# W applied before the gather: a second table of weighted rows in a two-layer graph kernel

**Trace summary.** How to read it: one execution, slowest core, us unless ns; L and a number is a source line. 1 busy time by engine, 2 the same in 40 slices (tenths; PEclk the granted TensorE clock), 3 DMA queues, 4 the chain that set the end, 5 groups by cost and what they waited for, 6 DMA issues and landing times.

```text
span 2108.5 us, 23714 instructions
## 1 busy us (share of the span) xinstructions
PE 1254.5 (59%) x4601; PEld 956.7 (45%) x4601; DVE 1369.6 (65%) x2248; ACT 657.4 (31%) x1478; POOL 1206.6 (57%) x1299
## 2 busy tenths in 40 slices
PE   0113544545444454544445105999999999999996
PEld 0001322323222232323233104878888888888885
DVE  8577576767767666776767552676656566566665
ACT  0001144434444444444444301222222222222222
POOL 0004777777777777777777557777777775000000
DMA  6573444444343434434343424555555555333332
GB/s 113 168 310 118 146 147 129 118 117 136 104 132 106 129 109 126 126 112 134 104 132 102 153 49 108 146 144 142 145 152 144 144 142 135 103 96 94 97 106 61
DMA packets 218853, 267.62 MB, mean 127 GB/s; under 512 B 145801, under 2 KB 151398, under 8 KB 218491
## 3 DMA queue, kind: packets, MB, share of 16 engines
q1 hardware_dynamic: 120207, 152.42, 24.6%
q0 software_dynamic: 42336, 51.61, 11.3%
q10 hardware_dynamic: 56148, 61.95, 8.8%
HBM read 157.71 MB, written 110.79 MB: 127 GB/s over the span
## 4 chain that ended last, share of the span: by engine, by line
POOL 26%; issue 19%; DVE 17%; PE 15%; DMA 9%; ACTq 7%; ACT 3%; another core or an unknown queue 3%; DVEq 1%; SPq 0%; POOLq 0%
POOL ring L632 20%; DMA ring<-edge_pairs,pair_idx 6%; POOL delta_table L636 5%; PE wide L1031 5%; PE p_feat L1021 5%; ACTq L856 4%; PE p_rows L995 3%; DVE feats L1265 3%; ACTq L857 3%; PE wide L988 2%; DVE xsum L1283 1%; DMA edge_rows<-ring 1%; DVE pair_tile L1292 1%; DVE K L1120 1%
## 5 line engine op out<-in xcount | busy, mean ns | idle before, releaser
L632 POOL DMA_INDIRECT ring<-edge_pairs,pair_idx x392 | 379.1, 967 | 177.8 <-issue 110.0
L636 POOL DMA_INDIRECT delta_table<-ring,row_idx x392 | 392.5, 1001 | 133.4 <-issue 111.2
L632 POOL DMA_INDIRECT ring<-x_table,dst_idx x392 | 373.7, 953 | 147.5 <-issue 115.2
L1031 PE MATMUL wide<-w_t,pair_tile 64*128 64x64 f32 x1568 | 385.1, 424 | 52.0 <-ACT pair_tile L863 52.0
L1021 PE MATMUL p_feat<-pair_tile 128*64 128x128 f32 x1568 | 385.2, 427 | 36.2 <-DVE pair_tile L1471 35.8
L1031 PEld LDWEIGHTS wide<-w_t,pair_tile 64*128 64x128 f32 x1568 | 348.6, 325 | 119.7 <-ACT pair_tile L863 70.4
L988 PE MATMUL wide<-feats,w 96*128 96x512 f32 x196 | 203.3, 1141 | 276.2 <-DVE feats L1270 276.2
L1021 PEld LDWEIGHTS p_feat<-pair_tile 128*64 128x64 f32 x1568 | 307.1, 223 | 60.7 <-DVE pair_tile L1471 38.7
L863 ACT ACTIVATE pair_tile<-p_feat 64x512 f32<-64x512 f32 x196 | 115.2, 588 | 644.6 <-PE p_feat L1021 625.1
L763 ACT ACTIVATE wide<-pair_tile,xneg 128x64 f32<-128x64 f32 x720 | 178.4, 299 | 258.6 <-DVE xneg L1285 252.6
L981 PE MATMUL p_feat<-ident,ring 128*32 128x128 f32 x392 | 101.0, 414 | 237.9 <-DVE ring L1246 237.8
(11 more groups left out here) (240 smaller groups left out, 1361.3 us busy)
## 6 DMA issues: line engine op xcount, KB each, us to landing
delta_table<-c_tile SPq DMA_DIRECT2D x49, 512.0 KB, 2.7
pair_tile<-delta_table SPq DMA_DIRECT2D x49, 512.0 KB, 5.4
x_table<-pair_tile ACTq DMA_DIRECT2D x49, 512.0 KB, 5.6
pair_tile<-x_table SPq DMA_DIRECT2D x49, 512.0 KB
pair_tile<-in_x SPq DMA_DIRECT2D x48, 512.0 KB, 4.1
pair_tile<-edge_rows SPq DMA_DIRECT2D x496, 32.5 KB
edge_rows<-ring POOLq DMA_DIRECT2D x49, 260.0 KB
out<-c_tile ACTq DMA_DIRECT2D x24, 512.0 KB
```

The source lines that it names most:

```text
L632: pool.indirect_dma_start(out=target, out_offset=None, in_=table, in_offset=bass.IndirectOffsetOnAxis(ap=at, axis=0)).then_inc(ready, 16)
L636: pool.indirect_dma_start(out=table, in_=source, in_offset=None, out_offset=bass.IndirectOffsetOnAxis(ap=at, axis=0), bounds_check=top, oo ...
L1031: ins = pe.matmul(gp[:, c, :], aggr[:, c * P:(c + 1) * P], w_t[:], start=True, stop=True)
```

**Timings so far.**

- median of 3 runs: 2112.0 us
- profiled execution's own time: 2110.83 us
- its span: 2108.5 us
- last scatter of the first loop: 1192 us
- first gather of `x1_table`: 1231 us
- PE busy: 1254.5 us (59%)
- DVE busy: 1369.6 us (65%)
- ACT busy: 657.4 us (31%)
- POOL busy: 1206.6 us (57%)
- DVE busy in 1900 to 2000 us: 62.0 us
- DMA engines, mean share 1300 to 1700 us / 1800 to 2000 us: 0.56 / 0.35
- TensorE clock granted: 1.00 throughout

**Computes.**

```python
seg_sum  = segment_sum(edge_attr, src, N)
seg_max  = where(cnt > 0, segment_max(edge_attr, src, N), 0)
seg_mean = seg_sum / maximum(cnt, 1)
h  = relu(concatenate([seg_sum, seg_max, seg_mean, u[0]]) @ W1 + b1) @ W2 + b2
x1 = layernorm(x + h)                              # per row of 64
aggr = segment_sum(x1[dst], src, N)                # 50,000 gathered rows
out  = layernorm(x1 + relu(aggr @ W.T + b))
```

**Modification.** W is loaded twice side by side and made into a block-diagonal 128x128 `w_two`. One step after a tile is normalised, TensorE turns it (8 transposes, two node rows of 64 at a time), ScalarE copies the turned tile, TensorE multiplies it by `w_two`, ScalarE copies the result and SyncE stores it in `xw_table`; tiles left after the loop do the same there, and the gathers wait for the last store. The second loop gathers from `xw_table`. Its 0/1 product has the 0/1 matrix as the stationary operand and its result is a node's sum in its final layout, with two PSUM buffers `gp`; the product with W and the copy `keep_aggr` are gone. The windows are split 9 (SyncE, row numbers read three at a time) and 7 (ScalarE, between its other work). `hid_p` of the first loop has one buffer where `p_hid` had two. The second loop's ReLU is cut in halves.

```diff
-SP_WINDOWS = 10
+SP_WINDOWS = 9
+BATCH = 3
+ACT_WINDOWS = TROWS - SP_WINDOWS
...
-                pe.matmul(p_hid[n], w1[:], feats[n][:], start=True, stop=True).then_inc(hid_psum, 1)
+                pe.matmul(hid_p, w1[:], feats[n][:], start=True, stop=True).then_inc(hid_psum, 1)
...
+            def turn_tile(i):
+                pe.wait_ge(xw_kept, i)
+                for k in range(TURNS):
+                    h, k_in = k // (TURNS // 2), k % (TURNS // 2)
+                    ins = pe.transpose(x_banks[:, h, k_in * P:(k_in + 1) * P],
+                                       x1[:, k * PAIR_ROWS:(k + 1) * PAIR_ROWS, :].rearrange("p c f -> p (c f)"), ident[:])
+                ins.then_inc(x_turned, 1)
+
+            def weigh_tile(i):
+                pe.wait_ge(xt_kept, i + 1)
+                for k in range(TURNS):
+                    h, k_in = k // (TURNS // 2), k % (TURNS // 2)
+                    ins = pe.matmul(x_banks[:, h, k_in * P:(k_in + 1) * P], xt[:, h, k_in * P:(k_in + 1) * P], w_two[:],
+                                    start=True, stop=True)
+                ins.then_inc(xw_psum, 1)
...
+            def turns_keep(i):
+                act.wait_ge(x_turned, i + 1)
+                act.activation(xt, x_banks, ACT.Copy).then_inc(xt_kept, 1)
+
+            def xw_keep(i):
+                act.wait_ge(xw_psum, i + 1)
+                act.wait_ge(xw_out, i * 16)
+                act.activation(xw.rearrange("p (h c) f -> p h (c f)", h=2), x_banks, ACT.Copy).then_inc(xw_kept, 1)
...
+            def xw_store(i):
+
+                sp.wait_ge(xw_kept, i + 1)
+                tile = sp.value_load(keep[0:1, FIRST + i:FIRST + i + 1], min_val=0, max_val=STEPS)
+                sp.dma_start(xw_table[tile_rows(tile), :].rearrange("(p c) f -> p c f", p=P), xw).then_inc(xw_out, 16)
...
-                        gather(near[s % RN][:, n, t, 0:FEAT], x1_table, dst_idx[:, s * PER + n, t:t + 1], l1_gathered[s % RN])
+                        gather(near[s % RN][:, n, t, 0:FEAT], xw_table, dst_idx[:, s * PER + n, t:t + 1], l1_gathered[s % RN])
...
-                    ins = pe.matmul(p_feat[q % 2][:, k * P:(k + 1) * P], win[t % 2][:, c, 0:FEAT], hot[t % 2][:, c, :],
-                                    start=True, stop=True)
-                ins.then_inc(agg_psum, 1)
...
-                    ins = pe.matmul(gp[:, c, :], aggr[:, c * P:(c + 1) * P], w_t[:], start=True, stop=True)
+            def add_rows(t, h):
+                pe.wait_ge(hot_ready, 2 * t + h + 1)
+                if t >= 2:
+                    pe.wait_ge(gz_ready, 2 * (t - 2) + h + 1)
+                for c in range(h * HALF_ROWS, (h + 1) * HALF_ROWS):
+                    ins = pe.matmul(gp[t % 2][:, c, :], hot[t % 2][:, c, :], win[t % 2][:, c, 0:FEAT], start=True, stop=True)
                 ins.then_inc(g_psum, 1)
...
+                for first in range(0, SP_WINDOWS, BATCH):
+                    firsts = [first_row(sp, t, c) for c in range(first, first + BATCH)]
+                    for k, row in enumerate(firsts):
+                        sp.dma_start(win[t % 2][:, first + k, :], edge_rows[bass.ds(row, P), :]).then_inc(win_in[t % 2], 16)
...
-            def keep_aggr(t, q):
-                act.wait_ge(agg_psum, t * QUARTERS + q + 1)
-                if t >= 1:
-                    act.wait_ge(g_psum, (t - 1) * QUARTERS + q + 1)
-                act.activation(aggr[:, q * COLS:(q + 1) * COLS], p_feat[q % 2][:], ACT.Copy).then_inc(agg_kept, 1)
```

More of the change, by code:

```diff
@@ L86 @@
 PLAN = STEPS + SETTLE
+TURNED = PLAN - FIRST
+STORED = FIRST + 3
 C0_PAIRS = (STEPS - 1) // 2
@@ L110 @@
 L_SQUARED, L_STD = range(1, 3)
+C_PAIR, C_PART, C_BLOCK, C_VISIT, C_X1, C_LANES = range(1, 7)
 LD, LA = L_DONE, L_STD
@@ L113 @@
 V_GR, V_ZSQ, V_STD = range(1, 4)
-V_PSUM, V_GPSUM = range(1, 3)
-VD, VA, VP = V_OUT, V_STD, V_GPSUM
+VD, VA = V_OUT, V_STD
 def gnn_kernel(nc, x, src, dst, edge_attr, u, W1, b1, W2, b2, W, b, out):
@@ L276, in gnn_kernel @@
         y, ysq, x1 = (carve((2 * RT + k) * at, TROWS) for k in range(3))
-        assert RT == 2 and SP_WINDOWS < TROWS
+        assert RT == 2 and SP_WINDOWS % BATCH == 0
         xsum = sb("xsum", [P, TROWS])
@@ L314, in gnn_kernel @@
         p_hid = [wide[:, (2 + n) * COLS:(3 + n) * COLS] for n in range(2)]
-        inverse_p = p_turn[1][0:EFEAT, :]
+        x_banks = wide[:, COLS:3 * COLS].rearrange("p (n c) -> p n c", c=COLS)
+        hid_p = p_hid[1]
         xc_p = p_turn[0].rearrange("p (c f) -> p c f", f=FEAT)
         yrstd = p_turn[0][:, 0:TROWS]
-        gp = wide[:, 0:TROWS * FEAT].rearrange("p (c f) -> p c f", f=FEAT)
         figures = wide[:, 2 * COLS:3 * COLS]
@@ L321, in gnn_kernel @@
         visits_spread = wide[:, 2 * COLS:4 * COLS].rearrange("p (n k) -> p n k", n=2)[:, :, 3 * TROWS + 24:3 * TROWS + 24 + BLOCKS // 2]
-        p_feat = [ps(f"p_feat{n}", [FEAT, COLS]) for n in range(PER)]
+        feat_banks = ps("feat_banks", [P, PER * COLS])
+        p_feat = [feat_banks[0:FEAT, n * COLS:(n + 1) * COLS] for n in range(PER)]
+        inverse_p = feat_banks[2 * EFEAT:3 * EFEAT, COLS:2 * COLS]
+        gp = [banks.rearrange("p (c f) -> p c f", f=FEAT) for banks in (wide[:, 0:TROWS * FEAT], feat_banks[:])]
         p_rows_banks = ps("p_rows", [P, PER * COLS])
@@ L387, in gnn_kernel @@
         coded, rows_out = sem("coded"), sem("rows_out")
-        win_sp = [sem(f"win_sp{n}") for n in range(2)]
-        win_act = [sem(f"win_act{n}") for n in range(2)]
+        win_in = [sem(f"win_in{n}") for n in range(2)]
         x1_back = [sem(f"x1_back{n}") for n in range(2)]
         rel_ready, hot_ready = sem("rel_ready"), sem("hot_ready")
-        agg_psum, agg_kept, g_psum = sem("agg_psum"), sem("agg_kept"), sem("g_psum")
+        g_psum = sem("g_psum")
         gz_ready, gr_ready, gsum_ready, gmean_ready = sem("gz_ready"), sem("gr_ready"), sem("gsum_ready"), sem("gmean_ready")
@@ L422, in tile_rows, with first_row @@
             return slice(r, r + parts * TROWS) if isinstance(t, int) else bass.ds(r, parts * TROWS)
+        def first_row(engine, t, c):
+            return nc.s_assert_within(engine.value_load(starts[0:1, t * TROWS + c:t * TROWS + c + 1]), 0, EDGES,
+                                      skip_runtime_bounds_check_because="a block starts after as many of the EDGES sorted rows as lie before it")
         def planned(tile):
@@ L438, in _ @@
             sp.dma_start(w1[:], W1[0:3 * EFEAT, :]).then_inc(weights_in, 16)
-            sp.dma_start(w_in[:], W).then_inc(weights_in, 16)
+            for k in range(PAIR_ROWS):
+                sp.dma_start(w_in[:, k, :], W).then_inc(weights_in, 16)
             sp.dma_start(dst_i[0:EDGE_PARTS, :], dst.rearrange("(p c) -> p c", p=EDGE_PARTS)).then_inc(dst_in, 16)
@@ L537, in _ @@
                     sp.wait_ge(lanes_ready, 1)
+                if s >= STORED:
+                    xw_store(s - STORED)
                 if s >= FIRST:
                     l0_tile(s)
+            for i in range(PLAN - STORED, TURNED - 1):
+                xw_store(i)
             for g in range(GROUPS - RD, GROUPS):
@@ L788, in l0_act @@
                     act.activation(std_warm[:], eps[:], ACT.Sqrt)
+                if i >= 1:
+                    turns_keep(i - 1)
+                if s < STEPS and tile is not None:
+                    tile_centre(i, 0)
+                if i >= 1:
+                    xw_keep(i - 1)
                 if s < STEPS:
-                    if tile is not None:
-                        tile_centre(i, 0)
                     l0_inverse(s * PER + 1)
@@ L795, in l0_act @@
                     l0_hidden(s, 0, s == 0)
-                    if tile is not None:
-                        tile_square(i)
+                if tile is not None:
+                    tile_square(i)
+                if s < STEPS:
                     if s + 1 < STEPS:
@@ L834, in left_finish, with xw_send @@
                 act.wait_ge(left_dve, (i + 1) * LD + L_DONE)
+            def xw_send(i, rows, sent):
+                act.wait_ge(xw_kept, i + 1)
+                act.dma_start(xw_table[rows, :].rearrange("(p c) f -> p c f", p=P), xw).then_inc(sent, 16)
             done = act.value_load(plan[0:1, PLAN:PLAN + 1], min_val=0, max_val=STEPS - 2)
             left = act.value_load(plan[0:1, PLAN + 1:PLAN + 2], min_val=1, max_val=STEPS - 1)
+            turns_keep(TURNED - 1)
+            xw_keep(TURNED - 1)
+            kept = act.value_load(keep[0:1, PLAN - 1:PLAN], min_val=0, max_val=STEPS)
+            xw_send(TURNED - 1, tile_rows(kept), xw_out)
             act.sem_inc(left_out, 16)
@@ L842, in _, with windows_open @@
                 act.dma_start(x1_table[tile_rows(tile), :].rearrange("(p c) f -> p c f", p=P), x1).then_inc(left_out, 16)
+                turns_keep(i + TURNED)
+                xw_keep(i + TURNED)
+                xw_send(i + TURNED, tile_rows(tile), xw_out)
             left_finish(left)
```

(121 more changed lines are left out.)

93 lines of the change are left out of this document (38 added, 55 removed).

**Estimate beforehand.** The prediction took POOL to pace the first loop and TensorE the second. From 2112 us, 225 less (200 pace, 25 start) plus 25 added gave 1912, taken as 1900 us, range 1845 to 1970.

**After the run.** The edit saved 11.2% of the run time.

The changed kernel takes 1875.3 us (median of four, 1870.8 to 1878.8) against 2112.0 us (2110.8 to 2113.8): a ratio of 0.888, 95% interval 0.887 to 0.889, or 237 us less. The profiled execution took 1875.5 us with a span of 1873.5 us.

What follows compares the result with a forecast made beforehand.

Steps and rivals of the forecast that it cites:

- three things that would end last: Second loop, TensorE relieved: POOL at 10.9 us, VectorE at 10.1 us per tile, window issue at 0.9 to 1.0 us each.
- The term that was mis-sized: the pace: Second loop: tiles go from 16.3 to an expected 12.2 us each, 200 us less over 49 tiles.
- The start and the list of visits: Second loop: these also run at the gather's pace, perhaps 25 us less.
- TensorE's own need: Second loop: TensorE keeps one of two product groups, 7.9 us per tile.
- its two groups: Second loop before the change: TensorE's products over `p_feat` and `wide`, said to fill 383.5 of 400 us.
- First loop: 10 us charged: First loop: added transposes, products, copies and store mostly fit inside POOL's pace; 10 us for steps where the chain shows.
- After the loop: 15 us charged: Between the loops: turn, product, copies and store of the last tiles stand ahead of the first gather, about 15 us.
- The two charges: Added work: 10 us in the first loop and about 15 us after it, 25 us together.
- The way to a slower kernel: Window issue and latency with two buffers keep the second loop at 16.3 us, first loop loses 20: about 2135 us, chance 0.03.

**Why the prediction was right, and where it missed.**

**The main cause.** The second loop was held by TensorE at 16.4 us per tile and now runs at 11.0 us, because its TensorE work fell from 64 records to 32 per tile, with a window issue that keeps up; the stretch from the first gather to the end is 260 us shorter. It is shown by giving the work back: with every 0/1 product done twice, 64 records again, the tiles were 13.7 us apart, TensorE had no gap, and the kernel took 1997.2 us in place of 1875.3. It did not return to 2112 us, as 64 of the new records take 13.6 us (0.212 us each), while the old mixture took 15.2 us of work (279.2 us for 1173 records) and about 1.2 us of waits per tile. So the new records are also shorter, with the operands swapped; what the swap alone is worth was not run.

**The new window issue was needed for about half of the gain.** With the old issue put back (ten windows one by one on SyncE, six in one go on ScalarE) the changed kernel took 1989.9 us and 13.7 us per tile. So 122 of the 237 us come with the rest of the change, and the other 115 only with the regrouped issue. The prediction named this issue as one of three things that would end last once TensorE was relieved, and it took the regrouping into its pace. The other order, the new issue in the old loop, was not run; there TensorE was busy 93 of 100 us from 1600 to 1700 us, which by that count leaves it little to give.

**The term that was mis-sized: the pace.** The prediction put 12.2 us per tile, from waits among POOL at 10.9, VectorE at 10.1 and the window issue. It measured 11.0 us from 1400 to 1800 us, and 11.2 us over all tiles: 536.6 us from the first tile's row sum to the last one's, against 782.3 us before. So the tiles gave 246 us where 200 were summed. The start and the list of visits, put at 25 us, gave 14: from the first gather to the first row sum it took 62.8 us in place of 76.9, and from the last row sum to the end 18 us in both kernels. Together that is 260 us where 225 were summed. TensorE's own need, put at 7.9 us per tile, was 7.1 us (7.09 us for 32 records), which no longer mattered. The 383.5 of 400 us that the prediction read for its two groups before count overlaps twice; by stretches it was busy 93 of 100.

**Which of the three sets it.** The prediction left that open, and the look of the profile misleads: VectorE is 90% busy and a gather step takes 10.95 us, but taking some 1.9 us of VectorE out of each tile (two row sums of 1.22 us became 0.28 us) gave only 7 us in total, halving the gathers gave 16 us, most of it the earlier start, and both together 22 us, with tiles still 11.3 us apart. What holds them is a ring through two engines: ScalarE's square, seven window issues among the two ReLU halves, the square root behind them, then VectorE's reciprocal and three operations on whole tiles, then the next square. Putting the square root ahead of the last two issues, in the kernel with half the gathers and short sums, took 42 us off (1853.0 to 1811.4). In the trace of the changed kernel the square root starts 0.05 us after the last issue ends (1605.86 after 1605.81), though the variance that it needs was there at 1604.12. The Trainium skill, "TensorE: Matmul & The Clock Gate", in the section "Architectural detail: the array is 16× 32×32, not 1× 128×128", says that the queues of ScalarE and VectorE are strictly first in, first out; the trace agrees. The move was not tried in the changed kernel itself. There a second path is as long: the row sum and the mean behind the ReLU end at 1606.29, the root at 1606.17, so the root alone would have little to give, and the gathers, one step per 10.95 us, stand next. This is also why the short sums alone gave 7 us: with them the reciprocal waited 0.84 us for the root.

**First loop: 10 us charged, none measured.** The added transposes, products, copies and store were expected to fit into POOL's pace with a small loss. They fit without any: the last scatter was issued at 1192.30 us in both kernels, though TensorE's busy time in the loop rose from 461 to 635 us.

**After the loop: 15 us charged, 24.9 measured.** The turn, copies and product of the last tile cost 8.2 us ahead of the first gather, and the earlier tile delays the last one by 5.2 us; the prediction had the work of the last tiles in its 15 us. It missed that SyncE, issuing in order, waits for the last weighted tiles before it loads the tiles left over: 11.6 us. The two charges, 25 us together, met the measured 24.9 us only because the two misses cancel, which is luck.

**The way to a slower kernel** was that windows with two buffers keep the pace at 16.3 us. Even with the old issue put back the pace was 13.7 us, and the first loop lost nothing, so it did not hold.

**What to carry to other kernels.**

When the leading engine is relieved, look for closed rings through two in-order engines before taking the busiest engine, or the one with the nearest rate, as the next limit; a ring can pace a loop while each engine in it has slack elsewhere, and where two paths around it are equally long, shortening one gains nothing. DMA issues placed on a compute engine are part of its order: put what another engine waits for ahead of them. When work moves to a stage paced by something else it may cost nothing there, but follow it to the seam between the stages, where the last of it stands alone and holds up whatever is queued behind.

**What the runs showed of the hardware.**

- The granted clock did not show in the time of these fp32 products. In the changed kernel it read 1.00 until 250 us, about 0.6 in the rest of the first loop, where the transposes and products of the tiles had joined, and 0.50 in the second loop, the 1.2 GHz level; but the products of the small network, 128x128 stationary with 64 columns, took 431 ns each against 429 ns at 1.00 before, and two records with 512 columns 2.08 us at the end of the first loop (0.57 from 1150 to 1200 us) against 2.07 us. Fourteen further executions of the kernel before had mean clocks of 0.54 to 1.00 and times of 2107.9 to 2112.8 us; its time does not follow the clock. The Trainium skill, "TensorE: Matmul & The Clock Gate", Part 1, gives streaming at the lower level half the rate of the upper. These measurements differ for fp32 pairs of weight load and product, and here they decide.
- Back to back, a record with a 128-column stationary operand and 64 moving columns took 0.212 us, at a clock of 0.50 (471 in 100 us, with every 0/1 product done twice).
- A window issue with its row number from memory took 1.0 to 1.1 us on SyncE one by one with a range check (ten in 10.1 us before, in 10.8 us with the old issue put back), and 0.7 us where the numbers of three were read ahead without one (nine in 6.2 to 6.6 us). On ScalarE, one by one in both kernels, it took 0.9 us with the check (six in 5.5 us) and 0.7 us without (four in 2.8 us).
